# A second pass over all nodes, cut into slots and placed inside the attention sums and row fetches

## The chip, the core and the metric

The kernel runs on one core of a Trainium2 chip. The metric is the device time of one execution in microseconds (us), given as a median of several runs. A core has five engines that run lists of instructions of their own and wait for one another by semaphores: TensorE (PE: matrix products and transposes, whose results go to PSUM), VectorE (DVE), ScalarE (ACT), GpSimd (POOL) and SyncE (SP, which here only issues DMAs). POOL also issues the indirect DMAs, that gather or scatter one row for each of 128 indices.

## The reference

Four layers of a graph network over 50000 nodes of 256 features and 25000 edges; each adds to its input and ends in a layer norm. The edges' targets are the square of a uniform number, so they crowd at low node numbers.

```python
edge_index = jnp.stack([src, dst])
x = _layernorm(x + _L0_gnn_ref(x, edge_index, edge_weight, ...))    # GCN, then two dense layers
x = _layernorm(x + _L1_gnn_ref(x, edge_attr_64, src, dst, ...))     # GAT, 8 heads, edge features
x = _layernorm(x + _L2_gnn_ref(x, edge_index, ...))                 # two GATs, 4 heads, self loops
x = _layernorm(x + _L3_gnn_ref(x, edge_index, edge_weight, ...))
```

The part that the change touches is the last layer, seen from a node without edges coming in (the sum over edges then is the node's own product):

```python
def _block(x, edge_index, edge_weight, g, bln, W, b):
    h = _layer_norm(x, g, bln)
    h = _gcn_conv(h, edge_index, edge_weight, W, b)   # h = x @ W.T; out = sum(h[row] * norm) + b
    h = jax.nn.relu(h)
    return x + h
x = _block(x, edge_index, edge_weight, ln6_g, ln6_b, W6, b6)
x = _block(x, edge_index, edge_weight, ln7_g, ln7_b, W7, b7)
return x @ Wp.T + bp
```

and of the two GATs `out = segment_sum(w * h[src], dst)`, the sum of rows weighted by the attention of each head.

## The kernel before

**Two ways through the layers.** Most nodes have no edge coming in. The kernel computes all nodes as if they had none, in two passes over 392 tiles of 128 nodes (98 groups of four): the first pass takes x through layers 1 to 3 and stores x3, the second pass takes x3 through layer 4 and stores the result `out`. Beside that it computes the true rows of the nodes that have edges, in 196 tiles of slots sorted by target, and at the end scatters these rows over `out`. The second pass also stores the products h3a and h3b of every node, since later stages gather rows of them for the edges.

**The order of stages**, one behind the other: sorting and opening, the sums of layer 1, the first pass, the second pass, `project_edges`, the attention and `sum_edges` "sum1" of layer 2, the slot pass `gat_in`; then twice `fetch_rows`, `attention`, `sum_edges` and a slot pass (`gat2` with `gat_mid`, `gat3` with `gat_out`); then "sum4", `gcn_mid`, "sum5" and `gcn_out`. Every stage is a block of its own: an engine goes on to the next only when all have ended.

**`second_pass`** (L1735 to L1952). In each group of four tiles: PE transposes x3 (`turn_6`, L1826), ACT flattens it out of PSUM (L1894), PE multiplies by W6 (L1832). DVE's `take_6` (L1921) takes the product out of PSUM into h3a, scaled by `again`, one number per node that takes the place of the first norm, plus the row c6. POOL adds b6 (L1803); DVE's `sum_4` makes max(0, .) + x3 = x4 (L1928) and its statistics (L1410, L1414). Behind the norm the same goes on with W7 (`take_7`, L1938, POOL's b7, L1809, `sum_5` for x5), then the product with Wp without a norm. x3 is loaded a second time; POOL adds bp to it (L1813), DVE's `sum_o` the product (L1949), and a last norm gives `out`. A `Norm` is in four steps: `stats` on DVE, `root` on ACT (L1421), `factors` on DVE (L1427, L1428) and `apply` on ACT, one operation a tile (L1435). The steps of one group run at different lags, so that in one round each engine works on several groups; the numbers in `in_slots(engine, groups, [(step, lag), ...])` are these lags, and the order of the list is the order on that engine.

POOL's list in the pass ends each round with `find_slots` (L666), two gathers of 8 bytes for 128 indices each. They look up the slot number `loc` of each edge's source, which `fetch_rows`, "sum4" and "sum5" use as gather indices.

**`sum_edges`** with heads (sum1, gat2_s, gat3_s) runs over 28 groups of seven slot tiles (EG = 28, GE = 7). SP loads the rows (L1050). DVE multiplies them by the weights in place (L1099) and makes seven running sums, each row plus the one before it where that has the same target (L1111); SP stores them (L1055). POOL, ACT and PE do nothing until the end, where POOL's two DMAs (L1035, L1039) and one product on PE carry a sum over the partition's edge. In "sum0", "sum4" and "sum5" ACT scales the rows instead.

**`fetch_rows`** has 28 groups too. POOL gathers seven times 128 rows (L1148), SP stores them, and DVE copies 8 columns of scores. PE and ACT have nothing.

**`gat_in`** has 49 groups of four tiles, with POOL adding the GAT's bias (`add_bias`, L2018) to rows in SBUF between a transpose by PE and the store by SP.

## Time and profile before

| | us |
|---|---|
| median of three runs | 8470.33 |
| the runs | 8450.1, 8470.33, 8496.19 |
| the profiled execution | 8474.61 |
| its span in the trace | 8472.8 |

The page gives the busy time of the engines over the whole span: PE 5301.0 us (63%), DVE 4879.7 (58%), POOL 4196.1 (50%), ACT 3709.4 (44%), and a mean granted clock of PE of 0.82 (1.00 is 2.4 GHz, 0.50 is 1.2 GHz). These shares are averages over stages with different limits. The stages, from the span's start, in us:

| stage | from | to |
|---|---|---|
| first pass | 1026 | 2781 |
| second pass | 2781 | 4161 |
| project_edges | 4161 | 4720 |
| attention | 4720 | 4783 |
| sum1 | 4783 | 4994 |
| gat_in | 4994 | 5358 |
| fetch, attention, sum of gat2 | 5358 | 5882 |
| gat_mid | 5882 | 6116 |
| fetch, attention, sum of gat3 | 6116 | 6640 |
| gat_out to the end | 6640 | 8473 |

In a row that groups instructions stand line, engine, operation, the names it writes and reads (without numbers: `second_x` is x4 or x5, `sum_run` is the same buffer in every sum stage), their shapes, the count; then busy us and mean ns of one; then the idle time ahead of them and what ended it.

### The profile page before, as it was taken

The numbers are of one execution on the slowest core, as the hardware profiler recorded it, in microseconds if no ns is written. First come the engines' busy times: TensorE is split into PE (matmuls) and PEld (weight loads), VectorE is DVE, ScalarE is ACT, GpSimd is POOL, SyncE is SP. The second block draws the span as 40 slices with busy tenths as digits, with TensorE's granted clock in tenths as the row PEclk, the third lists the DMA queues.
The fourth block names the chain that finished last, engine by engine and source line by source line (L and its number), as shares of the span: only waits on it lengthen the run. The fifth ranks groups of instructions, "written<-read, shape, count | busy, mean of one in ns | idle before, by whom it ended". The sixth has DMA issues, their size and how long they took to land. (4 is left out here: it accounts for less than half of the span.)

```text
span 8472.8 us, 104715 instructions
## 1 busy us (share of the span) xinstructions
PE 5301.0 (63%) x26204; PEld 4208.6 (50%) x26204; DVE 4879.7 (58%) x12539; ACT 3709.4 (44%) x7706; POOL 4196.1 (50%) x3512
## 2 busy tenths in 40 slices
PE   0892088888889899999799227201800383185077
PEld 0782066666667688888677126101700252053055
DVE  6101377777777677777511666146407794485398
ACT  0352277777777455555422026101500484364233
POOL 1757686666663566666567013630070224402677
PEclk9996599999999999999888568655955696597588
DMA  4674576666665455555455477658865785696586
GB/s 67 200 242 150 190 220 214 211 213 214 214 218 191 177 198 187 198 188 196 148 194 196 148 261 296 207 165 265 306 212 187 279 325 186 229 339 231 191 321 243
DMA packets 709059, 1824.75 MB, mean 215 GB/s; under 512 B 154860, under 2 KB 340466, under 8 KB 708430
## 3 DMA queue, kind: packets, MB, share of 16 engines
q1 hardware_dynamic: 532030, 1556.51, 51.9%
q0 software_dynamic: 126016, 255.86, 10.7%
q10 hardware_dynamic: 50768, 9.83, 0.9%
q14 instruction: 180, 1.47, 0.1%
q8 instruction: 65, 1.06, 0.1%
HBM read 945.66 MB, written 884.01 MB: 216 GB/s over the span
## 5 line engine op out<-in xcount | busy, mean ns | idle before, releaser
L1832 PE MATMUL second_ps_h<-w,second_t 128*128 128x256 f32 x3136 | 714.4, 381 | 13.8 <-ACT second_t L1894 6.7
L1523 POOL DMA_INDIRECT first_got<-sums,first_xw_in x392 | 418.1, 1067 | 450.3 <-PE first_ps_t L1549 332.6
L1832 PEld LDWEIGHTS second_ps_h<-w,second_t 128*128 128x128 f32 x3136 | 583.5, 191 | 89.2 <-issue 8.9
L1111 DVE SCALAR_TENSOR_TENSOR sum_run<-sum_run,not_first_d,sum_rows 128x256 f32<-128x256 f32 x588 | 284.9, 484 | 353.1 <-ACT sum_rows L1072 282.1
L1595 PE MATMUL first_ps_h<-wa,first_at 128*128 128x264 f32 x1568 | 403.4, 415 | 122.7 <-DVE first_x_in L1708 100.5
L1125 PE MATMUL sum_carry<-sum_run,carry_mat_d 128*128 128x256 f32 x6 | 3.7, 715 | 742.8 <-DVEq L1114 742.8
L1584 PE MATMUL first_ps_h<-w,first_zt 128*128 128x256 f32 x1568 | 453.4, 412 | 0.0
L1803 POOL TENSOR_TENSOR second_x<-second_h3a_out,b_all 128x1024 f32<-128x1024 f32 x98 | 232.2, 2370 | 406.1 <-DVE second_x L1943 393.7
L1029 POOL DMA_INDIRECT sum_rows<-h3b,loc x196 | 188.1, 960 | 484.1 <-DVEq L1082 424.7
L1595 PEld LDWEIGHTS first_ps_h<-wa,first_at 128*128 128x128 f32 x1568 | 312.4, 204 | 192.1 <-DVE first_x_in L1708 52.1
L1832 PE MATMUL second_ps_h<-wp,second_tp 128*128 128x256 f32 x1568 | 363.5, 385 | 42.4 <-DVE second_h3a_out L1921 36.8
L1607 PE MATMUL first_ps_h<-wb,first_bt 128*128 128x264 f32 x1568 | 367.0, 387 | 6.4 <-ACT first_h2a_out L1668 5.0
L1125 PEld LDWEIGHTS sum_carry<-sum_run,carry_mat_d 128*128 128x128 f32 x6 | 1.5, 311 | 743.7 <-DVEq L1114 743.7
L742 PE MATMUL project_ps_h<-ww,project_vt 128*128 128x256 f32 x1568 | 355.9, 380 | 0.2 <-ACT project_vt L755 0.2
L1832 PEld LDWEIGHTS second_ps_h<-wp,second_tp 128*128 128x128 f32 x1568 | 291.1, 190 | 98.1 <-issue 44.4
L874 PE MATMUL gat_a_own_ends_turned<-ident,gat_a_own_ends 128*8 128x128 f32 x2 | 0.8, 376 | 534.6 <-DVEq L883 534.6
L1148 POOL DMA_INDIRECT gat_f_rows<-h2b,loc x196 | 185.4, 946 | 298.1 <-PEq L1131 238.7
L1072 ACT ACTIVATE sum_rows<-sum_rows,weight_d 128x256 f32<-128x256 f32 x392 | 162.3, 494 | 355.1 <-DMA sum_rows<-h3a,loc 177.8
L1607 PEld LDWEIGHTS first_ps_h<-wb,first_bt 128*128 128x128 f32 x1568 | 291.3, 191 | 52.4 <-issue 7.4
L742 PEld LDWEIGHTS project_ps_h<-ww,project_vt 128*128 128x128 f32 x1568 | 291.3, 191 | 36.3 <-ACT project_vt L755 0.5
L1584 PEld LDWEIGHTS first_ps_h<-w,first_zt 128*128 128x128 f32 x1568 | 270.8, 192 | 69.8 <-issue 2.2
L1340 DVE COPY proj_rows_t<-proj_ps_t 128x256 f32<-128x256 f32 x196 | 82.3, 424 | 372.3 <-PE proj_ps_t L1302 189.3
(445 smaller groups left out, 16808.2 us busy)
## 6 DMA issues: line engine op xcount, KB each, us to landing
sums<-sum_run SPq DMA_DIRECT2D x112, 896.0 KB, 3.9
x<-first_x_out SPq DMA_DIRECT2D x196, 512.0 KB, 6.5
first_xw_in<-xw SPq DMA_DIRECT2D x98, 528.0 KB, 4.2
h2a<-first_h2a_out SPq DMA_DIRECT2D x98, 528.0 KB, 7.4
h2b<-first_h2b_out SPq DMA_DIRECT2D x98, 528.0 KB, 5.5
...
```

The lines of the kernel that those rows point to most:

```text
L742: last = nc.tensor.matmul(ps_h[:, half, j * D:(j + 1) * D], vt[:, s, c, tile * P:(tile + 1) * P], ww1[:, c, :], start=c == 0, stop=c == 1)
L1029: nc.gpsimd.indirect_dma_start(out=rows[:, u, j, :], out_offset=None, in_=source, in_offset=bass.IndirectOffsetOnAxis(ap=index[:, c:c + 1] ...
L1072: last = nc.scalar.activation(rows[:, u, j, 0:D], rows[:, u, j, 0:D], ACT.Copy, scale=(weights_of[:, bass.ds(g * GE + j, 1)] if factor_col ...
L1111: st.then(nc.vector.scalar_tensor_tensor(run[:, s, j, :], prev, t["not_first"][:, bass.ds(g * GE + j, 1)], rows[:, u, j, 0:D], ALU.mult, A ...
L1148: nc.gpsimd.indirect_dma_start(out=rows[:, u, j, :], out_offset=None, in_=table, in_offset=bass.IndirectOffsetOnAxis(ap=t["loc"][:, c:c + ...
L1340: nc.vector.tensor_copy(rows_t[:, b, :], ps_t[:, b, 0:D]).then_inc(flat, 1)
L1523: nc.gpsimd.indirect_dma_start(out=got[:, b, j, :], out_offset=None, in_=sums[:, :], in_offset=bass.IndirectOffsetOnAxis(ap=xw_in[:, b, j, ...
L1584: last = nc.tensor.matmul(ps_h[:, j, 0:D], zt[:, s, c, j * P:(j + 1) * P], w2[:, c, :], start=False, stop=c == 1)
L1595: last = nc.tensor.matmul(ps_h[:, j, 0:RW], at[:, s, c, j * P:(j + 1) * P], wa[:, c, :], start=c == 0, stop=c == 1)
L1607: last = nc.tensor.matmul(ps_h[:, j, 0:RW], bt[:, s, c, j * P:(j + 1) * P], wb[:, c, :], start=c == 0, stop=c == 1)
L1803: nc.gpsimd.tensor_tensor(x4[:, u, :, :], h3a_out[:, u % 2, :, :], b6_all[:, None, :].broadcast_to([P, GN, D]), ALU.add).then_inc(u6_done, 1)
L1832: last = nc.tensor.matmul(buf[:, j // 2, (j % 2) * D:(j % 2 + 1) * D], v[:, c, j * P:(j + 1) * P], w[:, c, :], start=c == 0, stop=c == 1)
```

## The change

`second_pass` is gone as a stage. Its work is in a class `NodeLayers`, which cuts it into 196 groups of two tiles and 207 slots (`SLOTS = NT // 2 + 11`); in slot n each engine does the steps of several groups, group n - lag for a step of that lag. A class `Weave` hands the slots out: 37 in each of sum1, gat2_s and gat3_s, spread over 32 turns, and 48 in each of gat2_f and gat3_f, spread over 28 turns. In each turn an engine does first its part of the edge work, then the slots' steps (in `fetch_rows` SP and DVE the other way round). The node buffers in SBUF live from `project_edges` to the last of these stages; the three transposes and three products of a slot have a PSUM bank each.

Further changes that come with it:
- In a sum with heads the multiplication by the weights moves from DVE (L1099) to POOL (`weigh`), one turn ahead of DVE's running sums. The loops there and in `fetch_rows` are written out.
- x3 is loaded once, into ten buffers. `again` is applied by ACT to x3 ahead of the transpose (y6), and c6 and c7 are added by PE, as a product of a row of ones with the bias. ACT takes h6 and h7 out of PSUM, which DVE did.
- The bias sums b6 and b7 are POOL's in the sum stages and DVE's in the fetch stages; bp is POOL's in both.
- `find_slots` goes to `gat_in`, in batches of four gathers ahead of each bias sum on POOL.

DVE in gat2_s before (`gat2_s_rows` the rows of edges, `gat2_s_run` the running sums):

```order
L1240 TENSOR_TENSOR gat2_w<-gat2_a_alpha,gat2_a_top 128x784
L1242 TENSOR_TENSOR coef<-gat2_a_own,gat2_a_top 128x4x196
L1084 MEMSET gat2_s_run 128x256
L1099 TENSOR_TENSOR gat2_s_rows<-gat2_s_rows,gat2_w 128x1792
L1111 SCALAR_TENSOR_TENSOR gat2_s_run<-gat2_s_run,not_first_d,gat2_s_rows 128x256 x7
```

and after, one turn with one slot (`nodes_...` are the buffers of the slots):

```order
L1125 SCALAR_TENSOR_TENSOR gat2_s_run<-gat2_s_run,not_first_d,gat2_s_rows 128x256 x7
L1464 RECIPROCAL nodes_ln7_rs<-nodes_ln7_sd 128x2
L1465 SCALAR_TENSOR_TENSOR nodes_ln7_nm<-nodes_ln7_mv,nodes_ln7_rs 128x2
L1464 RECIPROCAL nodes_ln_o_rs<-nodes_ln_o_sd 128x2
L1465 SCALAR_TENSOR_TENSOR nodes_ln_o_nm<-nodes_ln_o_mv,nodes_ln_o_rs 128x2
L1985 SCALAR_TENSOR_TENSOR nodes_x4<-nodes_x4,nodes_x3 128x512
L1447 BN_STATS nodes_ln7_stats<-nodes_x4 128x6 x2
L1451 BN_AGGR nodes_ln7_mv<-nodes_ln7_stats 128x2 x2
L1993 SCALAR_TENSOR_TENSOR nodes_x5<-nodes_x5,nodes_x4 128x512
L1998 TENSOR_TENSOR nodes_x3<-gat2_s_node_h2,nodes_x3 128x512
L1447 BN_STATS nodes_ln_o_stats<-nodes_x3 128x6 x2
L1451 BN_AGGR nodes_ln_o_mv<-nodes_ln_o_stats 128x2 x2
```

The multiplication is gone from DVE, and a slot's factors, sums and statistics stand between one group's running sums and the next.

POOL in sum1 after, one turn (before, POOL has nothing there but the two DMAs at the end):

```order
L1024 TENSOR_TENSOR sum1_rows<-sum1_rows,gat1_w 128x1792
L1867 TENSOR_TENSOR nodes_x4<-nodes_h6,b6_all 128x512
L1873 TENSOR_TENSOR nodes_x5<-nodes_h7,b7_all 128x512
L1885 TENSOR_TENSOR nodes_x3<-nodes_x3,bp_all 128x512
L1024 TENSOR_TENSOR sum1_rows<-sum1_rows,gat1_w 128x1792
```

The multiplication of the next group stands behind the slot's three bias sums.

POOL from the end of sum1 into gat_in, before:

```order
L1021 UNCONDITIONAL_BRANCH
L1035 DMA sum1_lead<-sums,lead_idx_d 128x256
L1039 DMA sums<-sum1_lead_out,lead_idx_d 25344x256
L998 UNCONDITIONAL_BRANCH
L2009 UNCONDITIONAL_BRANCH
L2018 TENSOR_TENSOR gat_in_out_x2<-gat_in_out_x2,gat_all 128x1024 x4
```

and after (`loc2` holds what `find_slots` looks up):

```order
L1051 DMA sum1_lead<-sums,lead_idx_d 128x256
L1055 DMA sums<-sum1_lead_out,lead_idx_d 25344x256
L998 UNCONDITIONAL_BRANCH
L2057 UNCONDITIONAL_BRANCH
L677 DMA gat_in_loc2<-node_tab_d,gather_idx_d 128x2 x4
L2066 TENSOR_TENSOR gat_in_out_x2<-gat_in_out_x2,gat_all 128x1024
L677 DMA gat_in_loc2<-node_tab_d,gather_idx_d 128x2 x4
L2066 TENSOR_TENSOR gat_in_out_x2<-gat_in_out_x2,gat_all 128x1024
```

Four gathers stand ahead of every bias sum.

The core of the diff; the lags are the second argument of `group`:

```diff
-            batch = 2
+            batch = 4
...
+                weave = Weave(ph, nodes, slots, EG + 4, True)
...
+                def weigh(pool, g):
+                    u = g % ahead
+                    pool.wait_ge(landed[u], per_group * (g // ahead + 1))
+                    nc.gpsimd.tensor_tensor(
+                        rows[:, u, :, :].rearrange("p j (h c) -> p j h c", h=heads),
...
+                        ALU.mult).then_inc(scaled, 1)
...
+                    for tau in range(weave.taus):
...
+                        if tau < EG and heads:
+                            weigh(pool, tau)
+                        weave.on_pool(pool, tau)
...
-                        if heads:
-                            dve.wait_ge(landed[u], per_group * (k + 1))
-                            st.then(nc.vector.tensor_tensor(
...
+                        dve.wait_ge(scaled, g + 1)
...
+                        if 0 <= tau - 1 < EG:
+                            add_up(tau - 1)
+                        weave.on_vector(dve, tau)
...
-        second_pass()
+        with phase("nodes") as ph2:
+            nodes = NodeLayers(ph2)
...
+                sum_edges("sum1", DST, edge_rows, None, w, 8, nodes=nodes, slots=37)
...
+                    fetch_rows(f"{name}_f", h[:, :], from_src, nodes, 48)
...
+            def at(self, tau):
+                if self.nodes is None:
+                    return range(0)
+                return range(self.first + self.slots * tau // self.taus, self.first + self.slots * (tau + 1) // self.taus)
...
+            X3, X4, X5 = 10, 4, 2
...
+            def on_sync(self, sp, n):
+                for g in self.group(n, 0):
+                    if g >= self.X3:
+                        sp.wait_ge(self.ln_o.normed, g - self.X3 + 1)
+                    sp.dma_start(self.x3[:, g % self.X3, :, :], self.rows(x3, g)).then_inc(self.x3_landed[g % self.X3], 16)
+                for g in self.group(n, 4):
+                    sp.wait_ge(self.h6_done, g + 1)
...
+                for g in self.group(n, 7):
+                    sp.wait_ge(self.h7_done, g + 1)
...
+                for g in self.group(n, 10):
+                    sp.wait_ge(self.ln_o.normed, g + 1)
...
+            def on_pool(self, pool, n, biases):
+                if biases:
+                    for g in self.group(n, 3):
+                        self.add_bias6(nc.gpsimd, pool, g)
+                    for g in self.group(n, 6):
+                        self.add_bias7(nc.gpsimd, pool, g)
+                for g in self.group(n, 5):
+                    pool.wait_ge(self.x4_done, g + 1)
+                    x = self.x3[:, g % self.X3, :, :]
+                    nc.gpsimd.tensor_tensor(x, x, bp_all[:, None, :].broadcast_to([P, self.M, D]), ALU.add).then_inc(self.x3_biased, 1)
...
+                        if bias is not None:
+                            nc.tensor.matmul(buf[:, j * D:(j + 1) * D], ones3[:, :], bias3[bias][:, 0:D], start=True, stop=False)
...
+                for g in self.group(n, 2):
...
+                    transposes(ps_t[0], self.y6[:, g % 2, :, :]).then_inc(self.turned6, 1)
+                for g in self.group(n, 5):
...
+                    transposes(ps_t[1], self.y7[:, g % 2, :, :]).then_inc(self.turned7, 1)
+                for g in self.group(n, 3):
...
+                    products(ps_h[0], self.t6[:, g % 2, :, :], w6, "c6").then_inc(self.made6, 1)
+                for g in self.group(n, 6):
...
+                    products(ps_h[1], self.t7[:, g % 2, :, :], w7, "c7").then_inc(self.made7, 1)
+                for g in self.group(n, 7):
...
+                    transposes(ps_t[2], self.x5[:, g % self.X5, :, :]).then_inc(self.turned_p, 1)
+                for g in self.group(n, 8):
...
+                    products(ps_h[2], self.tp[:, g % 2, :, :], wp, None).then_inc(self.made_p, 1)
...
+            def on_scalar(self, act, n, ps_t, ps_h):
...
+                for g in self.group(n, 4):
+                    self.ln7.root(act, g, 0)
+                for g in self.group(n, 9):
+                    self.ln_o.root(act, g, 0)
+                for g in self.group(n, 2):
...
+                    flatten(self.t6[:, g % 2, :, :], ps_t[0]).then_inc(self.flat6, 1)
+                for g in self.group(n, 5):
...
+                    flatten(self.t7[:, g % 2, :, :], ps_t[1]).then_inc(self.flat7, 1)
+                for g in self.group(n, 1):
...
+                    last.then_inc(self.y6_done, 1)
+                for g in self.group(n, 3):
...
+                    nc.scalar.activation(self.h6[:, g % 2, :, :].rearrange("p j d -> p (j d)"), ps_h[0][:, :], ACT.Copy).then_inc(self.h6_done, 1)
+                for g in self.group(n, 9):
...
+                    self.ln_o.apply(act, g, 0)
+                for g in self.group(n, 6):
...
+                    nc.scalar.activation(self.h7[:, g % 2, :, :].rearrange("p j d -> p (j d)"), ps_h[1][:, :], ACT.Copy).then_inc(self.h7_done, 1)
+                for g in self.group(n, 7):
...
+                    flatten(self.tp[:, g % 2, :, :], ps_t[2]).then_inc(self.flat_p, 1)
+                for g in self.group(n, 4):
...
+                    self.ln7.apply(act, g, 0)
...
+            def on_vector(self, dve, n, ps_t, ps_h, pool_adds):
+                for g in self.group(n, 4):
+                    self.ln7.factors(dve, g, 0)
+                for g in self.group(n, 9):
+                    self.ln_o.factors(dve, g, 0)
+                for g in self.group(n, 3):
...
+                    if not pool_adds:
+                        self.add_bias6(nc.vector, dve, g)
+                    dve.wait_ge(self.u6_done, g + 1)
...
+                    self.ln7.stats(dve, g, 0)
+                for g in self.group(n, 6):
...
+                    if not pool_adds:
+                        self.add_bias7(nc.vector, dve, g)
+                    dve.wait_ge(self.u7_done, g + 1)
...
+                for g in self.group(n, 8):
...
+                    dve.wait_ge(self.x3_biased, g + 1)
...
+                    self.ln_o.stats(dve, g, 0)
...
-                        in_slots(pool, SG, [(add_bias, 0)], U)
+                        straight(SG, [(lambda k, u: find_step(pool, U * k + u), 0), (add_bias, 0)], U)
+                        find_end(pool)
```

## Rows read from the trace of the kernel before

**Rows 1.** Busy us and instructions by stretch, with PE's granted clock, DMA share, GB/s.

```profile
2781.00:4161.00 1380.00, 1305.44 (x7056) 1144.68 (x7056) 1033.24 (x2746) 734.37 (x1274) 883.22 (x491) 0.99 0.51 187
4783.00:4994.00 211.00, 1.22 (x2) 0.50 (x2) 152.29 (x226) 0.81 (x1) 1.94 (x2) 0.50 0.77 245
4994.00:5358.00 364.00, 272.90 (x1176) 221.56 (x1176) 216.11 (x588) 217.84 (x491) 116.46 (x49) 0.85 0.75 285
5358.00:5609.00 251.00, 0.00 (x0) 0.00 (x0) 5.91 (x28) 0.00 (x0) 185.39 (x196) 0.50 0.67 207
```

**Rows 2.** POOL in order of time (start us, us, [idle]), both ends of the pass.

```profile
2784.29 0.96 POOL L677 DMA_INDIRECT second_loc<-node_tab_d,gather_idx_d  x1 [51.49 <-POOLq L177]
2785.56 0.95 POOL L677 DMA_INDIRECT second_loc<-node_tab_d,gather_idx_d  x1 [0.30 <-issue]
...
4161.99 0.99 POOL L1278 DMA_INDIRECT proj_rows<-x,gather_idx_d  x1 [29.33 <-PEq L1291]
```

**Rows 3.** Groups of operations, shapes apart: six of the pass, three elsewhere.

```profile
L1803 POOL TENSOR_TENSOR second_x<-second_h3a_out,b_all 128x1024 f32<-128x1024 f32 x98 | 232.2, 2370 | 406.1 <-DVE second_x L1943 393.7 <-DVE second_h3a_out L1921 12.2
...
L1435 ACT ACTIVATE second_o<-second_x_late,second_ln_o_nm,second_ln_o_rs 128x256 f32<-128x256 f32 x392 | 202.1, 586 | 9.2 <-DVE second_ln_o_nm L1428 9.2
...
L1410 DVE BATCH_NORM_STATS2 second_ln_o_stats<-second_x_late 128x6 f32<-128x256 f32 x392 | 137.7, 414 | 3.4
...
L1414 DVE BATCH_NORM_AGGREGATE second_ln_o_mv<-second_ln_o_stats 128x2 f32<-128x6 f32 x392 | 37.2, 157 | 15.1 <-DVE second_ln_o_stats L1410 11.8
...
L1421 ACT ACTIVATE second_ln_o_sd<-second_ln_o_mv,eps 128x4 f32<-128x4 f32 x98 | 29.2, 298 | 117.4 <-DVE second_ln_o_mv L1414 117.4
...
L1427 DVE RECIPROCAL second_ln_o_rs<-second_ln_o_sd 128x4 f32<-128x4 f32 x98 | 17.4, 178 | 10.7 <-ACT second_ln_o_sd L1421 2.5
...
L1072 ACT ACTIVATE sum_rows<-sum_rows,weight_d 128x256 f32<-128x256 f32 x392 | 162.3, 494 | 355.1 <-DMA sum_rows<-h3a,loc 177.8 <-DMA sum_rows<-h3b,loc 177.3
...
L763 ACT ACTIVATE project_rows<-project_ps_h 128x512 f32<-128x512 f32 x196 | 117.1, 598 | 180.6 <-PE project_ps_h L742 178.8 <-DMA xw<-project_rows 1.8
...
L495 DVE TENSOR_TENSOR sort_words<-sort_words,sort_signs 128x512 f32<-128x512 f32 x15 | 10.4, 695 | 0.5
```

**Rows 4.** The multiplication in the first attention sum, the same view.

```profile
L1099 DVE TENSOR_TENSOR sum_rows<-sum_rows,gat_w 128x1792 f32<-128x1792 f32 x28 | 56.7, 2025 | 16.3 <-DVE sum_run L1111 12.1 <-DMA sum_rows<-edge_rows 4.2
```

**Rows 5.** DVE and SP in order of time, in the same stage.

```profile
4879.83 4.26 DVE L1111 SCALAR_TENSOR_TENSOR sum_run<-sum_run,not_first_d,sum_rows 128x256 f32<-128x256 f32 x7
...
4884.42 0.34 SPq L1050 DMA_DIRECT2D sum_rows<-edge_rows  x1
```

**Rows 6.** POOL and DVE in gcn_out; then one line's min/median/max ns and when.

```profile
8054.66 2.40 POOL L2014 TENSOR_TENSOR gcn_out_in_agg<-gcn_out_in_agg,gcn_out_in_h 128x1024 f32<-128x1024 f32 x1 [1.51 <-DMA gcn_out_in_agg<-sums]
8054.90 3.25 DVE L2201 SCALAR_TENSOR_TENSOR gcn_out_r<-gcn_out_r,gcn_out_in_x 128x1024 f32<-128x1024 f32 x1
...
8058.07 3.75 DVE L2199 SCALAR_TENSOR_TENSOR gcn_out_r<-gcn_out_in_agg,dis_d,b_all 128x256 f32<-128x256 f32 x4
...
8058.50 2.64 POOL L2014 TENSOR_TENSOR gcn_out_in_agg<-gcn_out_in_agg,gcn_out_in_h 128x1024 f32<-128x1024 f32 x1 [1.44 <-DMA gcn_out_in_agg<-sums]
...
8061.85 1.23 DVE L2201 SCALAR_TENSOR_TENSOR gcn_out_r<-gcn_out_r,gcn_out_in_x 128x1024 f32<-128x1024 f32 x1
...
L2199 DVE SCALAR_TENSOR_TENSOR gcn_out_r<-gcn_out_in_agg,dis_d,b_all x196: 451/473/2646, 8053.2 to 8430.9; 128x256 f32<-128x256 f32 x196
...
L1428 DVE SCALAR_TENSOR_TENSOR second_ln_o_nm<-second_ln_o_mv,second_ln_o_rs x98: 161/161/2097, 2877.3 to 4152.8; 128x4 f32<-128x4 f32 x98
...
L1949 DVE TENSOR_TENSOR second_x_late<-second_ps_h,second_x_late x98: 1206/1225/1225, 2873.5 to 4149.0; 128x1024 f32<-128x1024 f32 x98
```

**Rows 7.** Waits in gat_in: who waits for whom, us, times, longest.

```profile
POOL gat_in_out_x L2018 <- PE gat_in_ps_t L2080: 236.9, 49, 16.1
...
ACT gat_in_out_x L1435 <- DMA x_in<-gat_in_out_x: 106.7, 45, 4.2
```

**Rows 8.** Ten us of project_edges, columns as in Rows 1.

```profile
4261.00:4271.00 10.00, 10.00 (x35) 7.99 (x34) 0.96 (x3) 1.94 (x5) 4.74 (x5) 0.50 0.39 130
```

542 lines of the change are left out of this document (253 added, 289 removed).

## The prediction

> **What bounds the kernel now.** I read four views, in this order.
>
> First, the busy time of the engines by stage [rows 1]. The second pass over all nodes takes 1380 us, and TensorE (PE) is busy 1305 of them at a granted clock of 0.99: that stage is bound by PE and nothing else. An attention-sum stage takes 211 us (three such stages) with PE idle, and VectorE (DVE) busy 152 us. A row-fetch stage takes 251 us (two of them) in which only GpSimd (POOL) works, issuing 196 gathers. So 1380 us of PE work stand beside 1133 us in which PE does nothing; that is what the change goes for. On paper the most it can give is all of 1133 us.
>
> Second, the first gathers of the second pass and of the stage behind it [rows 2]: 4161.99 - 2784.29 = 1377.7 us is what goes when the pass goes.
>
> Third, the groups of operations [rows 3, 4]: what a slot of two tiles costs each engine. Fourth, the instructions in order of time where POOL and DVE work at once [rows 6]: what they do to each other.
>
> **The parts.** The sum is made against the profiled execution, 8474.6 us (span 8472.8); it lies 4 us, 0.05%, above the median of the three runs, 8470.3.
>
> *1. The pass goes: -1377.7 us.* Its work isn't gone. Each of 196 slots asks PE for 1305.44/196 = 6.7 us [rows 1], and four small bias products are new, of which no row stands alone: 0 to 0.19 us each, what a product or transpose of the pass costs (1305.44/7056), so 6.7 to 7.5 us. I take 7.4, near the upper end, since a bias product writes as many columns as another.
>
> *2. What a slot costs on the other engines.* Half-size operations, from [rows 3]. ACT: square root 0.30; a 128x512 copy 0.60, or 0.53 if another follows (as the norm's 586 ns become 202.1/392 = 0.52 in a row of four); two scaled 128x256 copies 162.3/392 = 0.41 each; two norm applications 202.1/392 = 0.52 each. DVE: a 128x512 sum 0.70 (0.695 has a row); two bn_stats and two bn_aggr 0.35 + 0.41 + 0.15 + 0.22 = 1.13; the factors of both norms, twice 0.18 + 0.16 with gaps, 0.8. POOL: no 128x512 add has a row. It lies between half of the 128x1024 add, 1.2, and the whole, 2.4; I take 1.2, since the sums on DVE go with their size too (0.70 for 512 columns, 1.22 for 1024 [rows 3, 6]).
>
> By the Trainium skill (GPSIMD Engine Reference, section 3.1) an add of 2048 elements takes 4497 ns here; a line through that and the row gives 1.3 us for 512 and 4.0 for 1792. The total would be some 16 us higher by it.
>
> *3. A slot cannot be shorter than its loop.* The lags in the code close a ring: the last statistics of slot n on DVE release the second square root of slot n+1, which stands second in ACT's list; behind it come two flattening copies, the scaled copies and the copy of h6, and DVE needs h6 and later h7 before it comes to its last statistics again. In a fetch stage: ACT 0.25 (the root, less its overlap with what follows) + 0.53 + 0.53 + 0.83 + 0.60 = 2.75; then DVE, which there makes the bias adds as well: 0.7 + 0.8 + 1.13 + 0.7 + 0.7 + 0.7 + 1.13, with waits 6.0. That is 8.75 us. POOL's bp add, 1.2, can hold up DVE's sums of two SBUF operands (next part), which fill 3.1 of these 8.75 us, so it meets one every third time: 0.4 more, 9.15. A fetch stage has 48 slots: 48 x 9.15 + 10 = 449 us against 251. PE's 7.4 and POOL's gathers (251) lie under it. Two stages: **+396 us**.
>
> *4. POOL and DVE exclude each other.* [rows 6]: a DVE sum with both inputs in SBUF that begins while POOL adds takes 3.25 us, not 1.2; it ends 1.1 us, its own length, after POOL is done. The 128x256 form, normally 0.47, goes up to 2.65, and the 4-element factor from 0.16 to 2.10. A POOL add that begins between two DVE sums gets in after one of them. A DVE sum that reads PSUM never shows it (1.206 to 1.225 over 98 cases). In the sum stages the change gives POOL both the multiply, 2.03 us on DVE [rows 4, 5], and three adds a slot. The multiply there is 1792/1024 x 2.37 = 4.1 us if strides don't matter (bounds 2.4 and, at twice the rate, 8.3). All of it stands against the seven running sums, 4.26 us [rows 5].
>
> A round with one slot, from the end of POOL's b7 add: bp add 1.2; x5 on DVE, which waits for it, to 1.9; the multiply of the next group to 6.0, under which DVE makes its PSUM sum and statistics to 3.8. Then the seven sums, 4.26, with the b6 add of 1.2 let in among them (h6 is there at 3.8 + 2.75 = 6.55): 11.5. Factors 0.8: 12.3. ACT's two applications and h7, 1.03 + 0.6: 13.95. The b7 add and the hand-overs: **15.4 us**. A slot without a round: 3.8 + 2.75 + 1.63 + 1.2 = 9.4. A sum stage has 28 rounds and 37 slots: 28 x 15.4 + 9 x 9.4 + 15 (first rows, lead row at the end) = 531 us against 211, 210 and 210. Three stages: **+962 us**. That is 170 us of edge work not hidden in each: not the 0 that "inside the sums" suggests.
>
> By the Trainium skill (SBUF — State Buffer, "Who interferes with whom") a DVE instruction with two SBUF inputs and a POOL instruction that reads SBUF hold one read port in turn, whole instructions at a time. By it the round above stands; with the two engines free of each other the total would be rival B's.
>
> *5. Filling and draining.* The first 9 slots (in the first sum stage) and the last 8 have few steps: about -40 and -30, **-70 us**.
>
> *6. The slot numbers' lookup moves.* 196 gathers of 8 bytes go from the pass to the GAT input stage, four ahead of each bias add on POOL. There ACT waits 106.7 us for the store behind that add, and POOL waits 236.9 us for PE [rows 7]. Four gathers at 0.96 + 0.30 [rows 2] and the add, 2.37 [rows 3], are 7.4 us; a group takes 364/49 = 7.4. POOL is just full: 0 to +45, I take **+16**.
>
> *7. Queues and buffers: 0.* SP issues four node transfers a slot at some 0.35 us [rows 5], a slot behind ACT, with two slots to spare. DMA was busy 0.51 x 1380 = 704 us in the pass for five transfers per group; four remain, 563. With 0.77 x 211 and 0.67 x 251 already there, a sum stage comes to 0.5 of its time and a fetch stage to 0.7, below the 0.75 of the GAT input stage [rows 1]. The other sums and the attention between keep their work.
>
> *8. The clock.* PE starts each woven stage at the lower of its two levels, 1.2 of 2.4 GHz (the idle stages show 0.50), and its work of a slot, twice 7.4, takes some 14.5 us at it. The GAT input stage, PE busy 75%, has 0.85 on average [rows 1]; where PE was busy 10.00 of 10 us the grant was still 0.50 for a stretch [rows 8]. In a round of 15.4 us even a slow slot fits. Two slow slots a stage and some in the bare slots: 0 to +100, I take **+45**.
>
> Sum: 8474.6 - 1377.7 + 396 + 962 - 70 + 16 + 45 = 8446; on the median, **8445 us**. The change gives back all but some 30 us of what it takes away. About 0.5%, 42 us, is what a measurement of this kernel can tell from no change; the forecast lies inside that. Its own range, some 0.55 us up or down in each of the 207 slots: 8335 to 8560.
>
> **The rivals.**
>
> A. *A slot costs its busiest engine only.* If the ring were looser than I read it, a fetch slot costs PE's 7.4, a round the exclusive work alone (POOL 4.1 + 3 x 1.2, DVE 4.26 + 2 x 0.7 + 2 x 0.16: 13.7), a bare slot 7.4: fetch 365, sums 465. 8474.6 - 1377.7 + 228 + 764 - 70 + 16 + 45 = 8080. For it: the pass before kept PE at 95% with the same kinds of steps. Against: there no DVE step but the factors waited for an ACT step of its own slot, since DVE itself took h6 and h7 out of PSUM. Chance 0.12.
>
> B. *POOL and DVE don't meet.* Then x5 doesn't wait for bp (1.2), nor the seven sums for the rest of the multiply (6.0 - 3.8): a round 12.0, a bare slot 8.2, a stage 28 x 12.0 + 9 x 8.2 + 15 = 425, the total 8128. Against it stand [rows 6]. Chance 0.05.
>
> C. *Slower: POOL's multiply is dear.* Its second input takes one weight for 32 or 64 elements, at a stride; no POOL row has that. Every us above 4.1 lies on the ring of 84 rounds: +84 us. From 5.0 us on the kernel is slower by 0.5%; at 8.2 it is 8790. For it: nothing shows the form. Against: the DVE's own time for it, 2.03, is in line with its other forms, and POOL's broadcast add is no slower than its plain one. Chance 0.16.
>
> D. *Slower: the lower clock stays.* PE waits in half of each round; if the fetch stages keep 0.5, a slot is 14.5: 48 x (14.5 - 9.15) = +257 a stage. Half of that in both: 8700; all: 8960. It decides once the lower level holds for over a sixth of the two stages (+85 us). Chance 0.08.
>
> **How the numbers follow.** The forecast has 0.59, spread evenly over its range: 0.25 faster by over 0.5% (under 8428), 0.22 within, 0.12 slower (over 8513). With A and B faster is 0.42; with C and D slower is 0.35, since C's lower end gives 0.01 to the middle; within is 0.23. The range leaves out the lower half of A and the upper parts of C and D, together some 0.2: 8100 to 8700.
>
> **What would show it.** In the profile after: no second-pass rows; sum stages near 530 us and fetch stages near 450; DVE's 128x256 sums there with times up to POOL's multiply; the multiply near 4.1 us; the ring in the waits, DVE factors behind ACT's root, POOL's b7 add behind ACT, ACT's root behind DVE's statistics. Sum stages near 425 would say B; PE busy over 95% in the fetch at 0.5 would say D. Wrong at once would be slots that wait for DMA landings.

## The result and the profile after

The changed kernel takes 8182.14 us (median of four runs, 8168.54 to 8187.32) against 8464.17 for the kernel before in four runs: a ratio of 0.9649, 95% interval 0.9629 to 0.9669. It is 282 us faster. The forecast was 8445 us, with 8100 to 8700 as its range and 0.42 as the chance of a gain over 0.5%. The profiled execution has a span of 8166.7 us, 306 less than that of before.

The stages of both traces, from the first instruction of each to that of the next, and what the forecast gave:

| | before | after | difference | forecast |
|---|---|---|---|---|
| second pass | 1377.7 | 0 | -1377.7 | -1377.7 |
| two fetches | 507.4 | 835.8 | +328 | +396 |
| three sums | 644.6 | 1355.3 | +711 | +892 (962 less filling and draining) |
| gat_in | 361.0 | 420.3 | +59 | +16 |
| lower clock | | | in the stages above | +45 |
| first pass | 1754.6 | 1716.8 | -38 | 0 |
| all else | | | +11 | 0 |
| span | 8472.8 | 8166.7 | -306 | -29 |

The busy time by stretch in the trace after: the first sum, gat_in, the first fetch, the second sum, the second fetch, the third sum; columns as in [rows 1].

```profile
3365.00:3812.00 447.00, 321.34 (x1272) 216.62 (x1272) 338.61 (x666) 188.64 (x418) 227.99 (x127) 0.80 0.56 191
3814.00:4231.00 417.00, 280.35 (x1176) 224.84 (x1176) 224.04 (x588) 215.59 (x490) 342.21 (x246) 0.85 0.69 249
4234.00:4649.00 415.00, 400.73 (x1920) 284.38 (x1920) 300.48 (x844) 272.23 (x624) 270.85 (x244) 0.99 0.76 248
4708.00:5178.00 470.00, 369.16 (x1482) 251.30 (x1482) 357.47 (x753) 216.16 (x482) 245.13 (x141) 0.83 0.58 193
5414.00:5835.00 421.00, 406.82 (x1920) 287.75 (x1920) 303.01 (x844) 272.34 (x624) 268.60 (x244) 0.98 0.75 245
5894.00:6313.00 419.00, 320.67 (x1252) 217.55 (x1252) 324.44 (x675) 181.47 (x403) 220.65 (x122) 0.81 0.60 202
```

In the fetches PE, idle before, is busy 97% of the time at a clock of 0.98 to 0.99. In the sums no engine is: DVE, the busiest, has 357 of 470 us, and PE's clock is 0.80 to 0.83 on average. So the fetches have an engine near its limit, and the sums have a chain.

**One turn of the second sum**, in order of time (start us, us, engine, line, what; in brackets the idle time and its releaser). It runs from one b7 sum on POOL (L1873) to the next, 5014.68 to 5027.72: 13.04 us. The rows answer to [rows 5] and [rows 6] of before.

```profile
5014.68 1.26 POOL L1873 TENSOR_TENSOR nodes_x<-nodes_h,b_all 128x512 f32<-128x512 f32 x1 [4.46 <-ACT nodes_h L1966]
...
5015.90 1.27 POOL L1885 TENSOR_TENSOR nodes_x<-nodes_x,bp_all 128x512 f32<-128x512 f32 x1
...
5015.97 1.74 DVE L1993 SCALAR_TENSOR_TENSOR nodes_x<-nodes_x 128x512 f32<-128x512 f32 x1 [1.26 <-POOL nodes_x L1873]
5017.12 3.69 POOL L1024 TENSOR_TENSOR gat_s_rows<-gat_s_rows,gat_w 128x1792 f32<-128x1792 f32 x1
5017.63 0.68 DVE L1998 TENSOR_TENSOR nodes_x<-gat_s_node_h,nodes_x 128x512 f32<-128x512 f32 x1
5018.35 0.75 DVE L1447 BATCH_NORM_STATS2 nodes_ln_o_stats<-nodes_x 128x6 f32<-128x256 f32 x2
...
5019.41 5.69 DVE L1125 SCALAR_TENSOR_TENSOR gat_s_run<-gat_s_run,not_first_d,gat_s_rows 128x256 f32<-128x256 f32 x7
...
5022.48 1.29 POOL L1867 TENSOR_TENSOR nodes_x<-nodes_h,b_all 128x512 f32<-128x512 f32 x1 [1.67 <-ACT nodes_h L1956]
...
5025.81 0.16 DVE L1465 SCALAR_TENSOR_TENSOR nodes_ln_o_nm<-nodes_ln_o_mv,nodes_ln_o_rs 128x2 f32<-128x2 f32 x1
...
5026.07 1.09 ACT L1472 ACTIVATE nodes_o<-nodes_x,nodes_ln_o_nm,nodes_ln_o_rs 128x256 f32<-128x256 f32 x2 [3.66 <-DVE nodes_ln_o_nm L1465]
...
5027.07 0.57 ACT L1966 ACTIVATE nodes_h<-gat_s_node_h 128x512 f32<-128x512 f32 x1
...
5027.72 1.27 POOL L1873 TENSOR_TENSOR nodes_x<-nodes_h,b_all 128x512 f32<-128x512 f32 x1 [3.95 <-ACT nodes_h L1966]
```

Read it as the prediction's round. x5 (L1993), 0.69 us by itself, has its input at 5015.97 but starts its work only when POOL's bp sum is done: it shows 1.74. The multiplication (L1024) then waits for x5 and shows 3.69; where it meets nothing it takes 3.24. The PSUM sum (L1998) and the statistics run beside it undisturbed. The first of the seven sums waits for the multiplication's end at 5020.81, and one more for b6. Then come factors, ACT's two steps, and b7 again. The order of steps is the one forecast; their sizes are not.

### The profile page after: what moved, and what is told of

Same layout as the page of the kernel before. It is cut to its first block and busy times, and to the rows that moved or that the text cites. A ratio compares the mean times of both kernels' runs of the same rounds, so it can differ in the third digit from the quotient of the medians.

```text
span 8166.7 us, 104388 instructions
## 1 busy us (share of the span) xinstructions
PE 5797.9 (71%) x26988; PEld 4310.8 (53%) x26988; DVE 5054.1 (62%) x12843; ACT 4095.7 (50%) x8982; POOL 4390.0 (54%) x3698
## 5 line engine op out<-in xcount | busy, mean ns | idle before, releaser
L1125 DVE SCALAR_TENSOR_TENSOR sum_run<-sum_run,not_first_d,sum_rows 128x256 f32<-128x256 f32 x588 | 359.1, 611 | 351.1 <-ACT sum_rows L1095 321.1
L1893 PE MATMUL gat_f_node_h<-w,nodes_t 128*128 128x256 f32 x1536 | 441.6, 410 | 0.0
L1893 PE MATMUL gat_s_node_h<-w,nodes_t 128*128 128x256 f32 x1080 | 393.8, 499 | 0.0
L1472 ACT ACTIVATE nodes_o<-nodes_x,nodes_ln_o_nm,nodes_ln_o_rs 128x256 f32<-128x256 f32 x392 | 213.5, 596 | 306.2 <-DVE nodes_ln_o_nm L1465 306.2
L1458 ACT ACTIVATE nodes_ln_o_sd<-nodes_ln_o_mv,eps 128x2 f32<-128x2 f32 x196 | 57.8, 295 | 583.5 <-DVE nodes_ln_o_mv L1451 583.5
L1885 POOL TENSOR_TENSOR nodes_x<-nodes_x,bp_all 128x512 f32<-128x512 f32 x196 | 249.5, 1274 | 142.0 <-DVE nodes_x L1985 141.0
L2141 PE MATMUL gat_in_ps_h<-wa,gat_in_vt 128*128 128x264 f32 x784 | 235.4, 465 | 121.5 <-ACT gat_in_out_h_out L2191 121.2
L1873 POOL TENSOR_TENSOR nodes_x<-nodes_h,b_all 128x512 f32<-128x512 f32 x100 | 130.6, 1306 | 350.8 <-ACT nodes_h L1966 350.8
L1993 DVE SCALAR_TENSOR_TENSOR nodes_x<-nodes_x 128x512 f32<-128x512 f32 x196 | 242.0, 1234 | 118.6 <-POOL nodes_x L1873 115.2
L1125 DVE SCALAR_TENSOR_TENSOR gat_s_run<-gat_s_run,not_first_d,gat_s_rows 128x256 f32<-128x256 f32 x392 | 306.7, 782 | 12.0
```

Source lines behind the costliest of these rows:

```text
L1125: st.then(nc.vector.scalar_tensor_tensor(run[:, s, j, :], prev, t["not_first"][:, g * GE + j:g * GE + j + 1], rows[:, u, j, 0:D], ALU.mult ...
L1472: last = nc.scalar.activation(self.dst[:, b % self.dst_depth, j, :], self.src[:, b % self.src_depth, j, :], ACT.Identity, bias=self.nm[:, ...
L1885: nc.gpsimd.tensor_tensor(x, x, bp_all[:, None, :].broadcast_to([P, self.M, D]), ALU.add).then_inc(self.x3_biased, 1)
L1893: last = nc.tensor.matmul(buf[:, j * D:(j + 1) * D], v[:, c, j * P:(j + 1) * P], w[:, c, :], start=bias is None and c == 0, stop=c == 1)
L1993: nc.vector.scalar_tensor_tensor(x, x, 0.0, self.x4[:, g % self.X4, :, :], ALU.max, ALU.add).then_inc(self.x5_done, 1)
L2141: last = nc.tensor.matmul(ps_h[:, j, 0:width], vt[:, s, c, j * P:(j + 1) * P], weight[:, c, 0:width], start=bias is None and c == 0, stop= ...
```

## The experiments

**1. The multiplication back on DVE.**

```diff
-                        if tau < EG and heads:
-                            weigh(pool, tau)
...
                     def add_up(g):
                         u, s = g % ahead, g % 2
+                        if heads:
+                            weigh(nc.vector, dve, g)
```

> Only the multiplication by the attention weights goes back from POOL to DVE, ahead of the seven running sums; all else as in the changed kernel. In its trace a turn of the second sum stage is 13.04 us: POOL's b7 sum 1.27, bp 1.19, x5 0.55, the multiplication 3.10, seven sums with b6 4.29, factors and ACT's two steps 2.6. Theory one, POOL and DVE take turns at operations on SBUF: the 3.10 us become DVE's 2.03, but the PSUM sum and statistics that ran beside it (1.8) now stand ahead of it, so a turn is 13.04 - 3.10 + 1.8 + 2.03 = 13.8 us, the three sum stages some 20 us longer each, the whole 8182 + 60 = 8240 us. Rival, the two engines don't hinder each other and the turn is a chain of handovers alone: POOL's multiplication is hidden now and costs nothing, so DVE's 2.03 us come on top: 15.1 us a turn, the whole 8350 us.

Measured: 8224.11 us, 0.9698 (0.9678 to 0.9717) of before, 42 us more than the changed kernel. The second sum stage is 19 us longer, the third 27, the first 5 shorter. The turns are longer in the first one too, 13.9 us against 13.1 to 13.2; it is its first and last turns that are shorter there. A turn in the second one, from x5 to x5 on DVE:

```profile
5010.59 1.74 DVE L1993 SCALAR_TENSOR_TENSOR nodes_x<-nodes_x 128x512 f32<-128x512 f32 x1 [1.26 <-POOL nodes_x L1873]
...
5014.03 1.99 DVE L1024 TENSOR_TENSOR gat_s_rows<-gat_s_rows,gat_w 128x1792 f32<-128x1792 f32 x1
5016.05 4.49 DVE L1125 SCALAR_TENSOR_TENSOR gat_s_run<-gat_s_run,not_first_d,gat_s_rows 128x256 f32<-128x256 f32 x7
...
5024.47 1.74 DVE L1993 SCALAR_TENSOR_TENSOR nodes_x<-nodes_x 128x512 f32<-128x512 f32 x1 [1.26 <-POOL nodes_x L1873]
```

13.88 us a turn, as taking turns has it (13.8), not 15.1. So moving the multiplication to POOL is worth 0.8 us a turn, not the 2 us that it takes from DVE.

**2 to 4. The loop in the fetches, and PE.** Run 2 puts root, factors and application of the last norm one slot later; run 3 leaves out PE's products for c6 and c7, so that the stored rows lack these two biases; run 4 does both.

```diff
-            X3, X4, X5 = 10, 4, 2
+            X3, X4, X5 = 11, 4, 2
...
-                for g in self.group(n, 9):
+                for g in self.group(n, 10):
                     self.ln_o.root(act, g, 0)
```

```diff
-                    products(ps_h[0], self.t6[:, g % 2, :, :], w6, "c6").then_inc(self.made6, 1)
+                    products(ps_h[0], self.t6[:, g % 2, :, :], w6, None).then_inc(self.made6, 1)
```

> Root, factors and application of the last norm one slot later (lag 10 for 9, the store at 11, eleven x3 buffers), so that ACT's second root has its statistics a slot earlier and the loop of the prediction is open. Theory one, the loop alone sets the slot in the fetch stages (8.4 us there): a slot falls to the next longest, DVE's own steps 6.0 or PE's 7.4 as I had sized it: 415 and 421 us become 370, the whole 8182 - 95 = 8085 us. Rival, PE is full as well (400.7 of 415 us busy at a granted clock of 0.99): the fetch stages stay within 10 us, the whole within 25 us of 8182. In the sum stages both expect little, -10 to 0 us a stage, since there the factors stand behind the seven sums.

> The four small products that add c6 and c7 on PE are left out, so h3a, h3b and the output lack these rows; all else as in the changed kernel. Theory one (the loop sets the slot): the fetch stages stay at 415 and 421 us within 8. Rival (PE sets it): a slot loses 4 x 0.21 = 0.84 us, the stages fall by 40 us each to 375 and 381. The sum stages stay by both.

> Both edits at once: the last norm one slot later, and the products for c6 and c7 left out. If the loop alone sets the slot, this equals the run with the later norm alone. If PE alone sets it, this equals the run without the small products. If the two are of the same length, neither edit alone moves the fetch stages by over 15 us and both together take 40 us off each (415 to 375).

| | first fetch | second fetch | whole |
|---|---|---|---|
| changed kernel | 414 | 420 | 8182.14 |
| later norm | 395 | 396 | 8124.17, 0.9579 (0.9558 to 0.9599) of before |
| no small products | 413 | 418 | 8155.73, one run |
| both | 351 | 349 | 7989.32, one run |

Taking work from PE changes the fetches by 1 to 2 us while the loop is closed: the loop sets the slot. Opening the loop gives 22 us a stage, not 45: then PE is full. The waits say the same. In the changed kernel's first fetch (who waits for whom: us in all, times, longest):

```profile
ACT nodes_ln_o_sd L1458 <- DVE nodes_ln_o_mv L1451: 132.4, 47, 4.6
DVE nodes_x L1867 <- ACT nodes_h L1956: 86.6, 48, 5.0
```

ACT's second root waits for DVE's statistics in 47 of 48 slots, and DVE's b6 for ACT's h6: the loop, as forecast. With the later norm, the first row is gone, and in the same stage ACT waits for PE twice a slot:

```profile
ACT nodes_h L1956 <- PE gat_f_node_h L1893: 54.1, 48, 2.9
...
ACT nodes_h L1966 <- PE gat_f_node_h L1893: 44.7, 48, 1.0
```

The stretch itself (columns as in [rows 1]) has PE busy without a gap, 392.65 of 395 us, or 8.2 a slot:

```profile
4240.00:4635.00 395.00, 392.65 (x1920) 285.51 (x1920) 301.44 (x844) 282.61 (x624) 264.42 (x244) 0.99 0.80 261
```

The busy share alone would not show that PE is full: in run 5 below PE is busy 535 of 540 us too, and a slot there takes 8.4 us. The waits and run 4, which takes another 44 to 47 us off each fetch by leaving out PE's small products, show it.

My two expectations for run 2 both missed, and the result lies between them, since each took one bound alone: 8.4 (loop) and 8.2 (PE) lie that close.

**5. All slots in the fetches.**

```diff
-                sum_edges("sum1", DST, edge_rows, None, w, 8, nodes=nodes, slots=37)
+                sum_edges("sum1", DST, edge_rows, None, w, 8, nodes=nodes, slots=0)
...
-                    fetch_rows(f"{name}_f", h[:, :], from_src, nodes, 48)
+                    fetch_rows(f"{name}_f", h[:, :], from_src, nodes, 104 if name == "gat2" else 103)
```

> No slots in the three attention sums, 104 and 103 in the two row fetches; POOL still multiplies in the sums. Theory one (POOL and DVE take turns): a group of a bare sum takes the multiplication, 3.2 us, and the seven sums, 3.6, one behind the other, so such a stage is 28 x 6.85 + 10 = 202 us, as long as before the change (206) though DVE has 2 us a group less to do. Rival (they don't meet): the DVE's 3.6 us lie beside the multiplication and DMA sets the stage, 0.77 x 206 = 160 us. The fetch stages tell whether a slot's 8.4 us are its own: then 104 x 8.4 + 10 = 884 and 875 us, also behind the end of the gathers; if the gathers are part of them, slots without cover would fall towards 8.0 and the stages to 840. The whole by theory one 8385 us.

Measured: 8364.58 us, one run. The sum stages, without slots, are 228, 227 and 226 us, 21 longer than before the change (206). The fetches are 848 and 833 us, 8.1 us a slot on average. That is not a quicker slot: from one x5 to the next it is 8.3 to 8.4 us in nearly all of both stages, as in the changed kernel. The average is lower because the first slots of the one stage and the last of the other have few steps, which the 884 and 875 us of the expectation left out. A stretch of the first fetch behind its start (columns as in [rows 1]), and one slot in it in which POOL gathers nothing until its end:

```profile
4300.00:4840.00 540.00, 535.23 (x2571) 379.07 (x2571) 380.97 (x1110) 361.71 (x832) 213.80 (x185) 1.00 0.57 188
```

```profile
4502.05 0.69 DVE L1993 SCALAR_TENSOR_TENSOR nodes_x<-nodes_x 128x512 f32<-128x512 f32 x1
4508.63 1.27 POOL L1885 TENSOR_TENSOR nodes_x<-nodes_x,bp_all 128x512 f32<-128x512 f32 x1 [7.37 <-DVE nodes_x L1985]
4510.05 1.24 POOL L1170 DMA_INDIRECT gat_f_rows<-h2a,loc  x1
4510.49 0.69 DVE L1993 SCALAR_TENSOR_TENSOR nodes_x<-nodes_x 128x512 f32<-128x512 f32 x1
```

The seven gathers of a turn now stand beside three or four slots, and this slot, 8.44 us from x5 to x5, has none but at its end. So the 8.4 us are the slot's own, and the gathers have no visible part in them.

Two stretches of the second sum, DVE and POOL in order of time:

```profile
5055.99 6.27 DVE L1125 SCALAR_TENSOR_TENSOR gat_s_run<-gat_s_run,not_first_d,gat_s_rows 128x256 f32<-128x256 f32 x5 [4.14 <-DMA sums<-gat_s_run]
5058.07 3.39 POOL L1024 TENSOR_TENSOR gat_s_rows<-gat_s_rows,gat_w 128x1792 f32<-128x1792 f32 x1 [1.03 <-DMA gat_s_rows<-edge_rows]
...
5063.62 3.61 DVE L1125 SCALAR_TENSOR_TENSOR gat_s_run<-gat_s_run,not_first_d,gat_s_rows 128x256 f32<-128x256 f32 x7 [0.32 <-DVE gat_s_run L1125]
```

The first five sums of one group, beside the end of one multiplication and the whole of the next, take 6.27 us; seven without one take 3.61. Before the change seven took 4.26 [rows 5]. The sums themselves last 0.48 us in both traces; what shrank is the gap behind each, from 0.15 to 0.04 us. The loop around them was written out by the change; that this is the cause was not tried alone. That the bare stage is longer than 202 us lies in its transfers: POOL waits for rows to land and DVE for stores, as the brackets show. Why they come later than before was not followed.

**6. The lookup of slot numbers moved, in the kernel before.** Four gathers ahead of each `add_bias` in gat_in, none in the second pass.

```diff
-                    straight(NG, [(bias6, 3), (bias7, 8), (bias_p, 9), (find, 0)], U)
-                    find_end(pool)
+                    straight(NG, [(bias6, 3), (bias7, 8), (bias_p, 9)], U)
```

> The kernel before with one part of the change alone: the lookup of slot numbers goes from the second pass to gat_in, four gathers ahead of each bias sum. Theory one: POOL is full there by that alone, 8.1 us a group, so gat_in grows from 355 to 414 us, the second pass keeps its 1371 (PE sets it), and the whole is some 8535 us. Rival: the growth in the changed kernel comes from what stands around it (other buffers in SBUF, other loops); then gat_in stays near 355 us and the whole near 8475. The first pass, 38 us shorter in the changed kernel with the same instructions, should stay at 1746 us here by both.

Measured: 8541.42 us, one run; gat_in 414 us from its first instruction to its last (355 before), the second pass 1367 (1371), the first pass 1744 (1734). The lookup alone is the price in gat_in: 59 us, for 4 us in the second pass. It is more than the 7.4 us a group of the forecast, and the changed kernel's trace shows why, DVE and POOL in gat_in in order of time:

```profile
4105.51 1.21 DVE L2233 TENSOR_TENSOR gat_in_r<-gat_in_in_agg,gat_in_in_x 128x1024 f32<-128x1024 f32 x1
4105.72 1.84 POOL L677 DMA_INDIRECT gat_in_loc<-node_tab_d,gather_idx_d  x1 [0.16 <-issue]
...
4107.86 0.94 POOL L677 DMA_INDIRECT gat_in_loc<-node_tab_d,gather_idx_d  x1 [0.30 <-issue]
```

The gather beside DVE's sum of two SBUF operands takes 1.84 us and ends 0.84 behind it; the next takes 0.94. So it is in 46 of 49 groups: the 46 gathers that begin while this sum runs have a median of 1.84 and end 0.82 to 0.85 behind it; the 150 others have a median of 0.94, with none above 0.97. All but one of the 46 are the first of their four, but place alone does not do it: the four first gathers that begin outside such a sum take 0.96 to 0.97. A group becomes 8.1 us from one bias sum to the next, against 7.0 before.

**7. h7 ahead of the last norm's application on ACT**, on top of the later norm.

> On top of the later last norm, ACT takes h7 out of PSUM ahead of the last norm's two applications, so that h7 no longer waits for DVE's factors behind the seven sums. Theory one (turns at SBUF): a turn in a sum stage has 6.9 us of POOL and 8.7 of DVE, of which only 3.1 (PSUM sum and statistics) can lie side by side, so it can fall to 12.5 us at best from 13.0: 0 to -15 us a sum stage. Rival (the chain of handovers alone): 1.1 us of ACT leaves the chain, -30 us a sum stage. In the fetch stages PE is full at 8.0 us a slot with the later norm: no change there, 395 us. The whole 8124 - 20 = 8104 us by theory one, 8030 by the rival.

```diff
+                for g in self.group(n, 6):
+                    act.wait_ge(self.made7, g + 1)
...
                 for g in self.group(n, 10):
                     if g >= 2:
                         act.wait_ge(self.o_stored[g % 2], 16 * (g // 2))
```

Measured: 8264.71 us, 0.9761 (0.9742 to 0.9781) of before: 141 us slower than the later norm alone, where both theories saw a gain. The first fetch went from 395 to 429 us, the sums up by 22 to 32 each. Its waits in the first fetch:

```profile
ACT nodes_h L1962 <- PE gat_f_node_h L1893: 93.4, 48, 1.9
...
ACT nodes_h L1956 <- PE gat_f_node_h L1893: 56.1, 48, 1.8
...
PEld gat_f_node_t L1900 <- ACT nodes_y L1472: 35.9, 47, 0.8
```

h7 now asks for PE's W7 product 1.1 us earlier and waits 1.9 us a slot for it, against 0.9 with the later norm alone, and y7, the last step in ACT's list, for which PE waits, comes later. By these waits a loop through PE took the place of the one opened; no run tried that alone. I had looked at who waits for h7, not at what h7 waits for.

**8. Later norm, lookup spread, slots shared out anew.** The lookup's gathers stand between POOL's b6 and b7 in sum1 (four a slot) and two a group in gat_in; 32 slots in a sum stage, 56 and 55 in the fetches.

```diff
+                    if n < 32:
+                        for c in range(4 * n, 4 * n + 4):
+                            self.find_step(pool, c)
                     for g in self.group(n, 6):
                         self.add_bias7(nc.gpsimd, pool, g)
```

> On top of the later last norm: the lookup's gathers go one at a time, four in each of sum1's slots, between POOL's b6 and b7 sums, where POOL waits 4 us for h7, and two in each of the first 34 groups of gat_in; and the slots are shared out anew, 32 in each sum stage (one a turn) and 56 and 55 in the fetches. If the lookup alone made gat_in longer, it comes back to 355 us (-59). In sum1 four gathers are 5.0 us: +1 us a turn, +30 us. Five slots fewer in a sum stage are worth 5 x 9.4 = 47 us each, 15 more in the fetches cost 15 x 8.0 = 120 us: -21. The whole 8124 - 59 + 30 - 21 = 8075 us.

Measured: 8067.08 us, 0.9531 (0.9512 to 0.9549) of before. gat_in is back at 352 us. The whole came within 8 us of the sum of the four terms, and each term came about by itself: against run 2, gat_in is 63 us shorter, the three sums 8, 52 and 47, and the two fetches together 121 longer.

**9 and 10. Who makes the bias sums, and in which order.** Both start from the kernel of run 8. In run 9 DVE makes b6 and b7 in the sum stages too, and POOL's lookups stand ahead of bp; in run 10 POOL makes bp ahead of b7.

```diff
-                weave = Weave(ph, nodes, slots, EG + 4, True)
+                weave = Weave(ph, nodes, slots, EG + 4, False)
```

> The kernel of the run before (later norm, lookup spread, 32 slots a sum stage) with one change: in the sum stages too, DVE makes the bias sums b6 and b7, and POOL keeps the multiplication and bp. A turn there is 13.05 us now. Theory one (POOL and DVE take turns at SBUF): POOL's share falls from 6.9 to 4.4 us, DVE's grows from 8.7 to 10.1, of which 3 (statistics, PSUM sum) can lie beside POOL: some 11.7 us a turn, -37 us a sum stage, the whole 8067 - 110 = 7955 us. Rival (the two don't meet, the turn is a chain of handovers with DVE as its longest member): DVE's 1.4 us more come on top, less the 0.6 by which b7 is quicker: +0.8 a turn, +22 us a stage, the whole 8135 us.

> The same kernel with POOL's bp sum ahead of its b7 sum, in the time in which POOL waits 4 us for h7; DVE's x5 then finds POOL idle. Theory one: nothing gained, since the 1.27 us of bp now hold up DVE's seven sums, which run at that time, and the whole stays within 25 us of 8067. Rival (x5 waited for bp by order alone, and POOL's time in a wait is free): -1.2 us in each of 84 turns, the whole 7965 us.

Run 9: 7986.69 us, 0.9429 (0.9398 to 0.9460) of before, the fastest kernel of the study that leaves nothing out. A turn is 12.48 us, less than 13.05, though DVE has 1.4 us more to do. It is not the 11.7 hoped for (SP, DVE and POOL in order of time, second sum):

```profile
4862.85 0.34 SPq L1066 DMA_DIRECT2D gat_s_rows<-edge_rows  x1
...
4868.14 0.75 DVE L1447 BATCH_NORM_STATS2 nodes_ln_o_stats<-nodes_x 128x6 f32<-128x256 f32 x2
4868.51 3.24 POOL L1024 TENSOR_TENSOR gat_s_rows<-gat_s_rows,gat_w 128x1792 f32<-128x1792 f32 x1 [2.29 <-DMA gat_s_rows<-edge_rows]
...
4869.20 5.96 DVE L1125 SCALAR_TENSOR_TENSOR gat_s_run<-gat_s_run,not_first_d,gat_s_rows 128x256 f32<-128x256 f32 x7
...
4875.34 0.34 SPq L1066 DMA_DIRECT2D gat_s_rows<-edge_rows  x1
...
4880.99 3.24 POOL L1024 TENSOR_TENSOR gat_s_rows<-gat_s_rows,gat_w 128x1792 f32<-128x1792 f32 x1 [2.27 <-DMA gat_s_rows<-edge_rows]
```

The seven sums show 5.96 us instead of 3.61, since the multiplication still holds them up. It stands there because it waits some 2.3 us in nearly every turn of this stage for its rows to land. Without b6 and b7 POOL runs ahead until all four row buffers are full; SP can load a group only when the sums have freed its buffer (4862.85), and the multiplication begins 5.7 us later, when the rows are there. So a turn is now a loop of its own: load 5.7 us, multiplication 3.2, the sums behind it 3.4, the next load. Neither expectation had the landing in it. Whether an earlier load would bring the rest of the 11.7 was not tried.

Run 10: 8154.24 us, 0.9633 (0.9603 to 0.9663) of before, 87 us slower than run 8 where one theory saw no change and the other a gain. The same view shows what neither had counted:

```profile
4874.90 1.26 POOL L1873 TENSOR_TENSOR nodes_x<-nodes_h,b_all 128x512 f32<-128x512 f32 x1 [3.95 <-ACT nodes_h L1970]
4876.11 3.24 POOL L1024 TENSOR_TENSOR gat_s_rows<-gat_s_rows,gat_w 128x1792 f32<-128x1792 f32 x1
4876.19 3.72 DVE L1997 SCALAR_TENSOR_TENSOR nodes_x<-nodes_x 128x512 f32<-128x512 f32 x1 [1.26 <-POOL nodes_x L1873]
4879.83 0.68 DVE L2002 TENSOR_TENSOR nodes_x<-gat_s_node_h,nodes_x 128x512 f32<-128x512 f32 x1
```

x5 is released by b7, at the moment in which POOL goes on to its next operation. With bp there, x5 waited 1.2 us; with the multiplication there, it waits for all of that and shows 3.72, and the PSUM sum and statistics no longer lie beside it. So in these turns x5 waits for what stands on POOL right behind the operation that releases it.

## Why the prediction was right, and where it was wrong

**The time lies inside the stated range in part by luck.** The forecast was a change of some 30 us, too small to tell from none, with 0.42 for a gain; the gain is 282 us. The forecast's own range, 8335 to 8560, misses 8182. The stated range of 8100 to 8700 holds it because it reaches down for rivals A and B, and neither is what happened. What was right is the mechanism of three steps; what was wrong is their sizes.

**The size of the pass (step 1), the path (step 3) and the turns (step 4)** were right in kind. The pass went whole; in the fetches the loop through ACT and DVE set the slot (runs 2 and 3); in the sums POOL and DVE excluded each other (runs 1, 5, 9, 10 and the rows of the turn). Rival B, that they don't meet, falls with these rows, although its total, 8128, is the nearest of all: its sum stage of 425 us, against 452 on average, comes from a round of 12.0 without any waiting, and the rows show the waiting. By the Trainium skill (SBUF — State Buffer, "Who interferes with whom") this is a read port held for whole instructions; x5's 1.74 and 3.72 us, against 0.69 by itself, agree with it. Rivals C and D did not come: the multiplication takes 3.24 us, and the granted clock in the fetches is 0.98 to 0.99.

**The step that failed is the size of the round in step 4**, 15.4 us against 13.04. Two terms make nearly all of it:

- The multiplication, taken at 1792/1024 of POOL's add, 4.1 us, is 3.24, and 3.10 of it stand in the turn. Per element it is 1.81 ns against 2.31 for the add. The bounds that I gave, 2.4 to 8.3, held it; I had feared the weights' stride (rival C) and not thought that an operand that repeats could be cheaper. That this is the reason was not tried alone; it is a product and not an add, too.
- The seven sums with b6 were put at 5.46 us and took 4.29. The sums are 3.6 us in a row, not 4.26; the first, begun ahead by the trace, needs only 0.3 us behind the multiplication; and b6 held up one of them by 0.9 rather than adding 1.2.

The other steps of the round came within 0.2 us each; POOL's 128x512 add, taken at 1.2 without a row, is 1.27. Over the stage a turn is 13.1 us: 84 turns with 2.3 us less are 193 us. The sums came out 181 lower than forecast; the slots without a round took 9 to 11 us, not 9.4, and ate the 12 us between.

**The fetch slot** was put at 9.15 us and took 8.4. One slot of the first fetch, the loop once round:

```profile
4402.75 0.29 ACT L1458 ACTIVATE nodes_ln_o_sd<-nodes_ln_o_mv,eps 128x2 f32<-128x2 f32 x1 [2.65 <-DVE nodes_ln_o_mv L1451]
...
4405.33 0.69 DVE L1867 TENSOR_TENSOR nodes_x<-nodes_h,b_all 128x512 f32<-128x512 f32 x1 [1.89 <-ACT nodes_h L1956]
...
4411.19 0.29 ACT L1458 ACTIVATE nodes_ln_o_sd<-nodes_ln_o_mv,eps 128x2 f32<-128x2 f32 x1 [2.79 <-DVE nodes_ln_o_mv L1451]
```

ACT has the loop from 4402.75 to 4405.30 and DVE from 4405.33 to 4411.15, 2.55 and 5.8 us where I had 2.75 and 6.0, and bp's hold-up of 0.4 is 0.1 in this slot. PE's slot, put at 7.4 (step 1), takes 8.0 to 8.2 in run 2; the four small products, for which I allowed 0.7, are worth 0.9 there (run 4 against run 2, 44 us in 48 slots). With the loop that much too long and PE that much too short, I did not see that they nearly meet. Rival A, a slot at the cost of its busiest engine, was nearer in time (8080) for that reason, with the wrong price for PE.

**gat_in (step 6)** was at its upper bound and beyond: +59 where 0 to 45 was stated. POOL became full, as said; the term left out is the gather that waits for DVE's sum, 0.9 us a group, some 41 us in 46 groups. The rest is a group that was put at 364/49 = 7.4 us and took 7.0 before, since the 364 us hold the stage's first and last groups' waiting; POOL's 7.4 were longer than that already.

**The clock (step 8)**, +45, can't be read as a term of its own. PE's clock in the sums is 0.80 to 0.83, and in the second sum ACT waits for PE's products in all 14.6 us: the engines waited for the chain, and PE's slow slots fitted into it, as a part of that step said.

**The first pass** is 38 us shorter with the same instructions in the same order. From its first instruction to the next stage's, it takes 1714 to 1722 us in the changed kernel and all that were made from it, and 1755 and 1767 in the two with the old code. No step of the prediction has it, and its cause stays open; so 38 of the 306 us are not explained.

So 277 us separate the forecast from the profiled run: 181 in the sums, 68 in the fetches, 45 of clock, 38 in the first pass, less 43 in gat_in and 11 elsewhere. All but gat_in and the last 11 erred to the same side. Most of it is the two prices of the round, both taken from rows of other forms or of a loop that the change wrote anew.
